# The residual addition of a projection stage moved to GpSimd, with DVE's statistics one tile further behind

### What is the reference?

```python
hidden = hidden @ W_out + b_out
x = x + jax.nn.elu(hidden)
m = jnp.mean(x, axis=-1, keepdims=True)
v = jnp.var(x, axis=-1, keepdims=True)
xn = (x - m) / jnp.sqrt(v + 1e-5)
x = x + ffn(xn)      # router, 16 experts, shared expert
```

### What was edited?

GpSimd adds x to the activated product and still takes the roots: add_x of tile t, then the root of tile t - 1. DVE no longer adds x. Its moments come one tile behind the ELU sum (before: the same tile), the gathering of moments, the variance and the normalised rows two behind (before: one), the low halves three behind (before: two). ScalarE's float16 rows come three behind (before: two).

```diff
--- before.py
+++ after.py
@@ -28,7 +28,7 @@
 HIGH_EVEN_AT, COPY_LATER_AT, COPY_FIRST_AT, HIGH_AT = 1, 2, 4, 6
 OPERAND_AT, FOLD_LATER_AT, LOW_EVEN_AT, FOLD_FIRST_AT, COUNTS_AT, LOW_AT = 1, 4, 5, 7, 8, 11
 ROUTE_LAG = 6
-HIGH_LAG = 2
+HIGH_LAG = 3
 SPLIT_AFTER = [3, 5, 8, 11]
 LOW_SPLIT_AFTER = [7, 10]
 ROWS = 4
@@ -1046,12 +1046,24 @@
         for t in range(T - HIGH_LAG, T):
             high_row(t)
 
-    def roots(pool):
+    def sums_and_roots(pool):
+        def add_x(t):
+            pool.wait_ge(elu_added, t + 1)
+            if t % (T // 4) == 0:
+                pool.wait_ge(x_in[t // (T // 4)], 16)
+            pool.tensor_tensor(x1[:, t, :], x1[:, t, :], above[t % 2][:], ALU.add).then_inc(x1_ready, 1)
+
+        def root(t):
+            pool.wait_ge(var_ready, t + 1)
+            pool.tensor_tensor(rstd[:, t:t + 1], var[:, t:t + 1], power[:], ALU.pow).then_inc(rstd_ready, 1)
+
         pool.memset(power[:], -0.5).then_inc(power_ready, 1)
         pool.wait_ge(power_ready, 1)
-        for t in range(T):
-            pool.wait_ge(var_ready, t + 1)
-            pool.tensor_tensor(rstd[:, t:t + 1], var[:, t:t + 1], power[:], ALU.pow).then_inc(rstd_ready, 1)
+        for t in range(T + 1):
+            if t < T:
+                add_x(t)
+            if t >= 1:
+                root(t - 1)
 
     def vector(dve):
         def add_elu(t):
@@ -1060,12 +1072,6 @@
             dve.scalar_tensor_tensor(above[q][:], below[q][:], -1.0, above[q][:], ALU.add, ALU.add)\
                .then_inc(elu_added, 1)
 
-        def add_x(t):
-            dve.wait_ge(elu_added, t + 1)
-            if t % (T // 4) == 0:
-                dve.wait_ge(x_in[t // (T // 4)], 16)
-            dve.tensor_tensor(x1[:, t, :], x1[:, t, :], above[t % 2][:], ALU.add).then_inc(x1_ready, 1)
-
         def moments(t):
             dve.wait_ge(x1_ready, t + 1)
             dve.bn_stats(stats[:, t, :], x1[:, t, :]).then_inc(stats_ready, 1)
@@ -1095,21 +1101,19 @@
                                      flat(keep["w_sh"][0][:, f, :, :]), ALU.mult, ALU.subtract)\
                .then_inc(keep["w_low_ready"], 1)
 
-        for t in range(T + 2):
+        for t in range(T + 3):
             if t < T:
                 add_elu(t)
+            if 2 <= t <= T + 1:
+                gather_moments(t - 2)
+            if 3 <= t:
+                low_row(t - 3)
+            if 2 <= t <= T + 1:
+                spread(t - 2)
             if 1 <= t <= T:
-                gather_moments(t - 1)
-            if t < T:
-                add_x(t)
-            if 1 <= t <= T:
-                spread(t - 1)
-            if t < T:
-                moments(t)
-            if 2 <= t:
-                low_row(t - 2)
-            if 1 <= t <= T:
-                norm(t - 1)
+                moments(t - 1)
+            if 2 <= t <= T + 1:
+                norm(t - 2)
             if t in LOW_SPLIT_AFTER:
                 low_shared(LOW_SPLIT_AFTER.index(t))
 
@@ -1118,7 +1122,7 @@
         dve.tensor_scalar(keep["logits"][:].rearrange("p t e -> p (t e)"), p_l[:, 0:T * (E + 1)], 1.0 / WS, None,
                           ALU.mult).then_inc(logits_ready, 1)
 
-    return sync, scalar, vector, tensor, route, save_logits, roots
+    return sync, scalar, vector, tensor, route, save_logits, sums_and_roots
 
 
 def feed_forward(nc, ctx, sem, io, dram, keep, out, route, save_logits, roots):
```

### Where does the old version spend its time?

How to read it: one execution, slowest core, us unless ns; L and a number is a source line. 1 busy time by engine, 2 the same in 40 slices (tenths; PEclk the granted TensorE clock), 3 DMA queues, 4 the chain that set the end, 5 groups by cost and what they waited for, 6 DMA issues and landing times.

```text
span 1082.0 us, 33857 instructions
## 1 busy us (share of the span) xinstructions
PE 1036.5 (96%) x14604; PEld 871.3 (81%) x14604; DVE 849.6 (79%) x1457; ACT 688.4 (64%) x728; POOL 119.3 (11%) x180
## 2 busy tenths in 40 slices
PE   4998989999999999999898999999999999999998
PEld 4867989999999999984566777787777787777776
DVE  5759799999999999969978657667667667665575
ACT  3739789999999999957632035655655555563000
POOL 4000000000000000001100011121121121110740
PEclk9988989999999999999989999999999999999999
DMA  9960112231131113119771137777777777778761
GB/s 259 108 157 1 42 41 80 74 88 42 42 80 42 47 75 80 42 30 296 187 240 53 67 92 247 250 245 233 246 238 234 237 249 242 240 223 285 223 196 49
DMA packets 97893, 159.65 MB, mean 148 GB/s; under 512 B 38720, under 2 KB 38720, under 8 KB 95680
## 3 DMA queue, kind: packets, MB, share of 16 engines
q1 hardware_dynamic: 89520, 133.88, 38.4%
q0 software_dynamic: 8224, 23.60, 10.3%
HBM read 140.55 MB, written 21.10 MB: 149 GB/s over the span
## 4 chain that ended last, share of the span: by engine, by line
PE 64%; DVE 20%; ACT 9%; issue 5%; DMA 1%; DVEq 0%; SPq 0%; POOL 0%; POOLq 0%
PE p_gate_up L1408 19%; PE p_expert_gate_up L1408 10%; PE p_down L1432 9%; PE acc_later L883 6%; ACT over L674 6%; PE p_expert_down L1408 5%; PE acc_later L886 4%; DVE own L784 3%; PE acc_first L883 3%; DVE pick L806 2%; PE p_b L265 2%; PE p_x_turned L1443 2%; DVE pick L811 1%; PE acc_first L886 1%; PE p_a L265 1%
## 5 line engine op out<-in xcount | busy, mean ns | idle before, releaser
L674 ACT ACTIVATE over<-a_row,neg_b 128x2048 int8<-128x2048 f32 x172 | 332.5, 2000 | 0.0
L1408 PE MATMUL p_gate_up<-x_parts,w_shared_parts 128*128 128x256 f16 x2112 | 247.6, 274 | 1.2 <-issue 1.1
L883 PE MATMUL acc_later<-g,pick 128*128 128x132 f16 x2560 | 236.7, 222 | 3.5 <-DVE pick L806 3.5
L883 PEld LDWEIGHTS acc_later<-g,pick 128*128 128x128 fp8e4 x2560 | 234.0, 99 | 3.7 <-DVE pick L806 3.7
L1408 PEld LDWEIGHTS p_gate_up<-x_parts,w_shared_parts 128*128 128x128 f16 x2112 | 206.1, 98 | 38.0 <-issue 2.4
L886 PE MATMUL acc_later<-g,mask 128*128 128x66 f16 x2560 | 236.3, 197 | 0.0
L886 PEld LDWEIGHTS acc_later<-g,mask 128*128 128x128 fp8e4 x2560 | 233.4, 98 | 0.0
L1551 ACT ACTIVATE silu<-p_gate_up 128x256 f32<-128x256 f32 x88 | 33.7, 384 | 190.5 <-PE p_gate_up L1408 190.5
L883 PE MATMUL acc_first<-g,pick 128*128 128x132 f16 x1536 | 146.7, 223 | 4.8 <-DVE pick L806 3.0
L883 PEld LDWEIGHTS acc_first<-g,pick 128*128 128x128 fp8e4 x1536 | 141.3, 100 | 7.8 <-DVE pick L806 4.7
L886 PE MATMUL acc_first<-g,mask 128*128 128x66 f16 x1536 | 145.7, 198 | 0.0
(11 more groups left out here) (201 smaller groups left out, 1275.3 us busy)
## 6 DMA issues: line engine op xcount, KB each, us to landing
w_raw<-in_w_gate_up SPq DMA_DIRECT2D x43, 1024.0 KB, 5.9
w_raw<-in_w_down SPq DMA_DIRECT2D x42, 512.0 KB, 5.6
a_row<-a_rows SPq DMA_DIRECT2D x16, 1024.0 KB, 4.7
y_rows<-y_out SPq DMA_DIRECT2D x40, 256.0 KB, 5.9
w_raw<-in_w_shared SPq DMA_DIRECT2D x11, 768.0 KB, 6.5
x<-in_x SPq DMA_DIRECT2D x8, 1024.0 KB, 8.7
mask<-in_adj_t POOLq DMA_DIRECT2D x16, 256.0 KB, 20.1
xn_rows<-rows SPq DMA_DIRECT2D x16, 256.0 KB, 2.7
```

Of the source, the lines that this page charges most:

```text
L674: act.activation(over[o % OVER][:], a_row[h % 2][:], ACT.Sign, scale=-1.0, bias=keep["neg_b"][:, h * T + j:h * T + j + 1]).then_inc(over_r ...
L883: of_pick = pe.matmul(out, pick[j % RING][:, t * P:(t + 1) * P].bitcast(F8), operands[:, j, 0:2 * GW], start=(j == 0 and r == 0), stop=Fal ...
L1408: mm = pe.matmul(out_ap, lhs(a, c), rhs(b, c), start=(n == 0), stop=(n == 3 * count - 1))
```

### How fast was the old version?

| | before |
|---|---|
| median of 3 runs | 1083.44 us (1082.95 to 1086.87) |
| profiled execution | 1083.76 us |
| its span | 1082.0 us |
| PE busy | 1036.5 us (96%) |
| DVE busy | 849.6 us (79%) |
| ACT busy | 688.4 us (64%) |
| POOL busy | 119.3 us (11%) |

### What happened to the run time?

New time over old: 1.0072, so slower.

The kernel became slower: 1089.84 us in the median of 10 runs (1088.74 to 1092.72) against 1082.21 us (1080.29 to 1086.87) before, a ratio of 1.0072 with a 95% interval of 1.006 to 1.0084. The profiled execution took 1089.38 us, with a span of 1087.6 us.

The account below looks back on a forecast made before the run. The prediction took TensorE to bound the kernel, also in the projection's second half; an ELU sum 2.1 us earlier and a drain 2.4 us longer gave +0.3 us, so 1083.7 us, between 1081.0 and 1087.5.

Parts of the forecast that it names:

- The drain: From the last ELU sum to the last float16 row's end: grows from 5.7 to about 8.1 us, +2.4 us.
- an iteration of 2.3 us: In the end of the stage: the iteration after one full one of 2.5 us, with its wait for ScalarE.
- The last ELU sum was forecast 2.1 us earlier: End of the projection: from 534.60 to about 532.5 us, as DVE's and ScalarE's lag behind the last product shrinks.
- DVE's period: Projection's second half: falls from about 3.1 to about 2.5 us a tile, below TensorE's, nearly all becoming idle time.
- the 11.1 us taken off it: Projection: DVE loses the 0.69 us addition for each of 16 tiles, but tiles can't come faster than TensorE's 3.11 us.
- GpSimd's addition, estimated at 1.1 us: GpSimd in the projection: twice its 523 ns pass over half as many elements; with the root fits into 3.11 us.
- The way to a slower kernel that the prediction named: GpSimd's addition of 2.5 us or more delays ScalarE past TensorE's pace, some 0.5 us a tile: about 1092 us; slower 0.10.
- The sum: End of the projection: -2.1 us for the earlier ELU sum, +2.4 us for the drain, +0.3 us carried unchanged to the end.

### Why was the prediction wrong?

**The cause.** The main cause of the 7.6 us is the later order of DVE's list, which the change brings along with the move of the addition: moments one tile behind, normalised rows two, low halves three. With x added on DVE again and only the later order kept, the kernel took 1089.18 us, 6.9 us above the kernel before (ratio 1.0063, 1.0046 to 1.008); with the move as well the ratio is 1.0072 (1.006 to 1.0084), which these runs can't tell from it. The move in the order of before was not run. In the profiled executions the move does show, as 2.9 us at the shared expert's first down product (551.69 against 548.80 us), where the order shows as 5.4 us (548.80 against 543.37 us). The order costs in two places. Rearranging only the work behind the last ELU sum took 2.1 us off the kernel with x on DVE (1087.06 us) and 2.4 us off the changed kernel (1087.46 us). Letting the router follow seven tiles behind instead of six, as its rows now come later, took another 2.45 us off the kernel with x on DVE (1084.61 us). In each of these three steps the intervals of the two medians overlap or touch; the traces bear them out, as the end of the stage (from the last ELU sum to the end of the last float16 row) fell by 2.50 us (9.27 to 6.77) and by 2.50 us (9.66 to 7.16), and with the later router the last ELU sum came 1.9 us earlier. About 2.6 us remain against the kernel before (ratio 1.0024, 1.0014 to 1.0035). The end of the stage is still 1.07 us longer there (6.77 against 5.70 us); the rest isn't told apart.

**The drain was mis-sized.** The prediction counted 8.1 us from the last ELU sum to the end of the last float16 row, against 5.7 before. It took 9.66 us. One part is a held row (1.48 us instead of 0.55, 0.93 us). The other is the list: in the last two iterations each variance stands behind the low half of an earlier tile, and that waits for ScalarE. The last such round took 2.66 us from row to row (544.75 to 547.41 us); the prediction had one wait for ScalarE in its sum, in an iteration of 2.3 us, and there were two. With the end rearranged no variance stands behind a waiting low half, and it took 7.16 us.

**The last ELU sum was forecast 2.1 us earlier and came 4.4 us later** (538.96 against 534.60 us). This step failed most. The prediction left the end of the last product where it was, at 530.86 us, and let DVE's and ScalarE's lag behind it shrink from 3.74 to 1.6 us. Measured were an end of the last product at 533.40 us, 2.5 us later, and a lag of 5.56 us. With x on DVE in the later order the last product ended at 533.37 us too, with a lag of 3.09 us. So most of TensorE's delay comes with the order, and the longer lag with the move. Two things were missing in the prediction.

First, DVE's period. It was put at 2.5 us, by taking the 0.69 us addition out of 3.1 us; measured were 3.6 us. GpSimd's addition and DVE's normalised row are released by the same root (1/sqrt of the variance, which GpSimd makes), start 0.07 us apart, and the row ends 0.28 us after the addition: 1.48 us instead of 0.54, in 14 of 16 tiles. DVE got rid of 0.61 us a tile, the distance from the addition's start to the next instruction's, and waited 0.93 us longer. From this order with x on DVE to the one with x on GpSimd that is an estimate of 13 x 0.93 - 15 x 0.61 = 2.9 us for the steady part, from the first ELU sum to the last; measured were 3.2 us (54.86 against 51.66 us), and DVE was busy 3.3 us longer there (50.63 against 47.37 us). In the medians it doesn't show beyond their intervals. The same hold by itself, an unused addition of 512 columns on GpSimd behind each root with x on DVE, took 1096.65 us, 7.5 us more, and half the columns 2.2 us more.

The Trainium skill states the rule in "SBUF — State Buffer", section "Who interferes with whom": a tensor_scalar of DVE in its two-port mode, and an instruction of DVE with two inputs in SBUF against a GpSimd one that reads SBUF, contend with GpSimd for a pair of ports that both engines share, and the one that comes second is blocked until the other is over. The traces agree on both kinds: the row, a tensor_scalar with one tile as input, took 1.48 us, and when the addition was moved beside the low half, that took 1.80 us instead of 0.69 and the row 0.55 again. They agree on who is held, too: in the two tiles where the low half began just before the addition (0.08 us in one), the addition took 1.72 us instead of 1.27. The moments, with one input, took 0.69 us beside an addition, as they do alone. So the kernel with the addition beside the low half was no faster, at 1091.0 us: of DVE's four long instructions for a tile only the moments can run beside the addition. The low half and the row are held, and the ELU sum, with two inputs, took 0.96 us instead of 0.69 beside an addition at the start of the changed kernel.

Second, the router. The prediction let TensorE run at 3.11 us a tile without asking when the router's operands arrive. TensorE works in order, and logits of tile t - 6 stand between two products. In the later order the low halves, DVE's second part of the router's rows, come later, so up to 530 us TensorE waited longer for them: 5.1 us in the changed kernel and 3.9 us with x on DVE, against 2.8 us before. Behind one such wait of 1.91 us a product took 4.43 us instead of 2.75, and the granted clock of 500 to 520 us was 0.91, so that a part ran at the lower of the two levels, 1.2 GHz instead of 2.4; before it was 1.00 there. With x on DVE the longer waits (1.1 us) and the slow product (1.7 us) add up to the 2.8 us by which TensorE took longer from its first product to its last (51.34 against 48.59 us). The steady part was 2.1 us longer (51.66 against 49.56 us), and 49.87 us with the router seven behind, where the waits up to 530 us were 1.9 us and one product was still slow.

**What held.** TensorE's tile at full clock is 3.11 us also after (527.02 to 530.13 us), so a faster DVE couldn't have shortened the stage by the 11.1 us taken off it. GpSimd's addition, estimated at 1.1 us, took 1.27 us. The way to a slower kernel that the prediction named, an addition of 2.5 us or more that holds up ScalarE, had the right side and the wrong mechanism: the kernel is slower through the order, and in the traces also through DVE's row, for which an addition of 1.27 us was enough.

**The sum.** It was +0.3 us. The marks give +5.3 us for the steady part, +4.0 us for the end and -0.9 us for an earlier start: 8.3 us at the first down product. Of these 6.9 us are left at the first `p_expert_down` product and 5.6 us at the end of the same two executions; the medians are 7.6 us apart. The prediction also started from 1083.44 us, the median of three runs of before, which was 1082.21 us in ten.

### What carries over to other kernels?

Before moving an elementwise pass from DVE to GpSimd, write down what DVE runs beside it: if that is a row like the normalised one, or has two inputs in SBUF, it is held for what is left of GpSimd's pass, here 0.93 us a tile for 0.61 us saved. A lag added to hide a slow engine is paid for twice, in the last iterations, where the list should be written out in the order in which results become ready, and at each consumer that stands in order on another engine with a lag of its own. So ask of each consumer whether its lag still covers the producer, and test order and move apart.

### What did the runs show of the hardware?

- An instruction of DVE that comes just behind GpSimd's add doesn't take its whole time after it: the 128x512 float32 row of 0.54 us ended 0.27 to 0.29 us after the addition, with 1.27, 1.04 and 0.61 us of addition alike, and the low half of 0.69 us ended 0.55 us after it. So part of the held instruction's own time overlaps the wait.
- GpSimd's 128x512 float32 addition took 1.27 us with two operands and 1.04 us with one tile as both; DVE's took 0.69 us.
- Who is held depends on who starts first: the low half behind the addition took 1.80 us, and the addition 0.08 us behind the low half took 1.72 us instead of 1.27. The moments, with one input, took 0.69 us beside an addition, as alone.
- A wait of TensorE doesn't settle the clock by its length alone: behind 1.79 and 1.91 us a product took 4.44 and 4.43 us, behind 1.75 us in the changed kernel (at 507.71 us) it took its usual 2.75, and behind the wait of 2.13 us of the kernel before (at 511.63 us) the granted clock of the stretch stayed 1.00.
